# A graph-attention kernel: the aggregation of a group moves into the next step, in two halves

### Which function is being tuned?

```python
h = maximum(layernorm(x), 0)
support = (h @ weight).reshape(-1, H, D).transpose(1, 0, 2)
f1, f2 = einsum(support, u)[:, None, :], einsum(support, v)[:, :, None]
masked = leaky_relu(f1 + f2, 0.2) * adj
mask = masked != 0
m = max(where(mask, masked, -inf), axis=2)          # 0 where a row has no edge
e = where(mask, exp(masked - m), 0)
attn = e / e.sum(axis=2)                            # 0 where the sum is 0
out = einsum('hnm,hmd->hnd', attn, support)         # heads side by side
x = x + out + bias + h @ proj_w.T + proj_b
```

### What was edited?

TensorE: `offsets(g)` moves from the end of the step before to the head of its own step; `aggregate` takes one tile, and a group's two tiles are aggregated one step later, the first ahead of the edge records, the second behind the reference products. VectorE: the first word picking goes ahead of the one-hot; `output` takes one tile, the first behind the row maximum, the second behind `list_own`. ScalarE: the exponential goes ahead of clearing a ring slot. `onehotT` has three buffers where it had two. The loop of TensorE has one step more.

```diff
--- before.py
+++ after.py
@@ -154,7 +154,7 @@
         reach = sb("reach", [P, GS])
         distance = sb("distance", [P, GS, P])
         onehot = sb("onehot", [P, 2, GS, P])
-        onehotT = sb("onehotT", [P, 2, GS, P])
+        onehotT = sb("onehotT", [P, RING, GS, P])
         edge_rec = sb("edge_rec", [P, 2, GS, SENT])
         edge_slot = sb("edge_slot", [P, GS])
         slot_hot = sb("slot_hot", [P, 2, GS, SPILL])
@@ -422,7 +422,7 @@
             def row_scores(g):
                 pe.wait_ge(s_score, g + 1)
                 for b in range(groups[g][1]):
-                    mm = nc.tensor.matmul(ps_row[:, b].rearrange("p k h -> p (k h)"), onehotT[:, g % 2, b],
+                    mm = nc.tensor.matmul(ps_row[:, b].rearrange("p k h -> p (k h)"), onehotT[:, g % RING, b],
                                           score_slot[:, b].rearrange("p k h -> p (k h)"), start=True, stop=True)
                 mm.then_inc(s_row, 1)
 
@@ -432,43 +432,44 @@
                     mm = nc.tensor.matmul(ps_ref[:, b], onehot[:, g % 2, b], row_ref[:, b], start=True, stop=True)
                 mm.then_inc(s_refe, 1)
 
-            def aggregate(g):
-                first, size = groups[g]
+            def aggregate(g, b):
                 if g > 0:
-                    pe.wait_ge(s_out, first)
-                for b in range(size):
-                    pe.wait_ge(s_weighted, first + b + 1)
-                    for k in range(BLOCKS):
-                        mm = nc.tensor.matmul(ps_agg[:, b, 0:ROW], ident[:] if k < OWN else onehotT[:, g % 2, b],
-                                              gathered[:, g % RING, b, k], start=(k == 0), stop=(k == BLOCKS - 1))
-                    mm.then_inc(s_agg, 1)
+                    last, n = groups[g - 1]
+                    pe.wait_ge(s_out, last + min(b, n - 1) + 1)
+                pe.wait_ge(s_weighted, groups[g][0] + b + 1)
+                for k in range(BLOCKS):
+                    mm = nc.tensor.matmul(ps_agg[:, b, 0:ROW], ident[:] if k < OWN else onehotT[:, g % RING, b],
+                                          gathered[:, g % RING, b, k], start=(k == 0), stop=(k == BLOCKS - 1))
+                mm.then_inc(s_agg, 1)
 
             pe.wait_ge(s_staged, TILES)
-            offsets(0)
-            for g in range(G + 1):
+            for g in range(G + 2):
                 new = [t + 1 for t in picks[g] if t + 1 < TILES]
+                if g < G:
+                    offsets(g)
                 for t in new[0:1]:
                     pack_places(t)
                     for u in range(UNITS // 2):
                         pack_unit(t, u)
+                if g >= 2:
+                    aggregate(g - 2, 0)
                 if g < G:
                     edge_records(g)
-                if g > 0:
+                if 0 < g <= G:
                     row_scores(g - 1)
                 for t in new[0:1]:
                     for u in range(UNITS // 2, UNITS):
                         pack_unit(t, u)
-                if g > 0:
+                if 0 < g <= G:
                     edge_refs(g - 1)
+                if g >= 2:
+                    for b in range(1, groups[g - 2][1]):
+                        aggregate(g - 2, b)
                 for t in new[1:]:
                     pack_places(t)
                     for u in range(UNITS):
                         pack_unit(t, u)
-                if g + 1 < G:
-                    offsets(g + 1)
-                if g > 0:
-                    aggregate(g - 1)
-                if g == G:
+                if g == G + 1:
                     pe.wait_ge(s_check, 1)
                     nc.tensor.matmul(ps_list[0:1, 0:1], missed[:, 2:3], ones_f[:], start=True, stop=True)
                     nc.tensor.matmul(ps_list[0:1, 64:64 + TILES], ones_b[:], spilled[:], start=True,
@@ -592,10 +593,10 @@
             for g in range(G + 2):
                 if g < G:
                     record_edges(g)
+                if 0 < g <= G:
+                    exponential(g - 1)
                 if RING <= g + 1 < G:
                     clear(g + 1)
-                if 0 < g <= G:
-                    exponential(g - 1)
                 if g >= 2:
                     store_out(g - 2)
                 if g + 1 < G:
@@ -821,7 +822,7 @@
                 v.tensor_scalar(idx[:, g % RING, 0:size, OWN], edge_nbr[:, 0:size], -1.0, float(LAST), ALU.mult,
                                 ALU.add).then_inc(s_idx_spill, 1)
                 for b in range(size):
-                    v.tensor_scalar(onehotT[:, g % 2, b], row_no[:], rec[:, b, E_ROW:E_ROW + 1], None, ALU.is_equal)
+                    v.tensor_scalar(onehotT[:, g % RING, b], row_no[:], rec[:, b, E_ROW:E_ROW + 1], None, ALU.is_equal)
 
             def scores(g):
                 first, size = groups[g]
@@ -880,37 +881,35 @@
                     v.tensor_tensor(r, r, rows[:, :, HF:].unsqueeze(3).to_broadcast([P, BLOCKS, H, HD]),
                                     ALU.mult).then_inc(s_weighted, 1)
 
-            def output(g):
-                first, size = groups[g]
-                dve.wait_ge(s_agg, first + size)
-                after(step(v.tensor_single_scalar(denom[:, 0:size], ps_agg[:, 0:size, HF:ROW], 0.5, ALU.max)))
-                after(step(v.reciprocal(rdenom[:, 0:size], denom[:, 0:size])))
-                for b in range(size):
-                    t = first + b
-                    if t >= 4:
-                        dve.wait_ge(s_stored[t % 4], 16 * (t // 4))
-                    for h in range(H):
-                        cols = slice(h * HD, (h + 1) * HD)
-                        last = v.scalar_tensor_tensor(out_tile[:, t % 4, cols], ps_agg[:, b, cols],
-                                                      rdenom[:, b, h:h + 1], base[:, t, cols], ALU.mult, ALU.add)
-                    last.then_inc(s_out, 1)
+            def output(g, b):
+                t = groups[g][0] + b
+                dve.wait_ge(s_agg, t + 1)
+                after(step(v.tensor_single_scalar(denom[:, b], ps_agg[:, b, HF:ROW], 0.5, ALU.max)))
+                after(step(v.reciprocal(rdenom[:, b], denom[:, b])))
+                if t >= 4:
+                    dve.wait_ge(s_stored[t % 4], 16 * (t // 4))
+                for h in range(H):
+                    cols = slice(h * HD, (h + 1) * HD)
+                    last = v.scalar_tensor_tensor(out_tile[:, t % 4, cols], ps_agg[:, b, cols], rdenom[:, b, h:h + 1],
+                                                  base[:, t, cols], ALU.mult, ALU.add)
+                last.then_inc(s_out, 1)
 
             dve.wait_ge(s_based, TILES)
             list_own(0)
             for g in range(G + 2):
-                if g < G:
-                    one_hot(g)
                 n = picked
                 for at, t in enumerate(picks[g][0:1]):
                     n = pick_words(t, at)
+                if g < G:
+                    one_hot(g)
                 if 0 < g <= G:
                     scores(g - 1)
                 if g < G:
                     list_spill(g)
-                if g >= 2:
-                    output(g - 2)
                 if 0 < g <= G:
                     row_maximum(g - 1)
+                if g >= 2:
+                    output(g - 2, 0)
                 for at, t in enumerate(picks[g][1:]):
                     n = pick_words(t, at + 1)
                 if 0 < g <= G:
@@ -919,6 +918,9 @@
                     picked = split_words(picks[g][0], len(picks[g]), n)
                 if g + 1 < G:
                     list_own(g + 1)
+                if g >= 2:
+                    for b in range(1, groups[g - 2][1]):
+                        output(g - 2, b)
                 if 0 < g <= G:
                     weigh(g - 1)
                 if g == G - 1:
```

### What does the profiler show before the change?

How to read it: one execution, slowest core, us unless ns; L and a number is a source line. 1 busy time by engine, 2 the same in 40 slices (tenths; PEclk the granted TensorE clock), 3 DMA queues, 4 the chain that set the end, 5 groups by cost and what they waited for, 6 DMA issues and landing times.

```text
span 947.2 us, 11228 instructions
## 1 busy us (share of the span) xinstructions
PE 706.7 (75%) x3015; PEld 446.4 (47%) x3015; DVE 646.0 (68%) x2725; ACT 126.8 (13%) x478; POOL 538.5 (57%) x602
## 2 busy tenths in 40 slices
PE   3889999999558776687777677777767777776554
PEld 1556666666235444444444444444444444544343
DVE  4466666664467687778767777877777787776764
ACT  0223332332110000101000000100000010000010
POOL 4445445445476756557575755657575565755350
PEclk9989999999768898877989887898989789898866
DMA  8999999999999999989999998999999899999210
GB/s 307 407 385 403 404 405 406 403 403 412 339 391 334 351 401 350 398 315 400 339 368 385 349 397 317 399 340 385 368 350 399 313 397 344 398 356 339 102 48 19
DMA packets 115391, 329.82 MB, mean 348 GB/s; under 512 B 13472, under 2 KB 40274, under 8 KB 115328
## 3 DMA queue, kind: packets, MB, share of 16 engines
q1 hardware_dynamic: 79232, 277.89, 75.2%
q0 software_dynamic: 18432, 34.30, 11.0%
q10 hardware_dynamic: 17664, 16.91, 5.1%
HBM read 328.99 MB, written 16.91 MB: 365 GB/s over the span
## 4 chain that ended last, share of the span: by engine, by line
PE 43%; DVE 37%; DMA 11%; issue 3%; POOL 3%; ACT 2%; POOLq 0%; SPq 0%; DVEq 0%; ACTq 0%
PE ps_agg L442 24%; DMA att<-in_x 9%; DVE att L880 6%; PE ps_words L380 6%; DVE out_tile L894 5%; PE ps_two L380 4%; DVE cand L736 3%; PE ps_two L361 2%; PE ps_agg L361 2%; DVE codes_rest L761 2%; DVE record L762 2%; DVE stats L770 1%; DVE record L760 1%; DVE onehotT L824 1%; DVE row_max L858 1%
## 5 line engine op out<-in xcount | busy, mean ns | idle before, releaser
L665 POOL DMA_INDIRECT att<-support_table,idx x384 | 424.0, 1104 | 264.4 <-DVE idx L795 130.0
L442 PE MATMUL ps_agg<-att,ident 128*128 128x260 f32 x640 | 199.5, 471 | 48.6 <-DVE att L880 48.4
L442 PEld LDWEIGHTS ps_agg<-att,ident 128*128 128x128 f32 x640 | 149.6, 239 | 79.8 <-issue 49.0
L380 PE MATMUL ps_words<-adj_raw,pack_w 128*128 128x512 fp8e4 x640 | 171.5, 406 | 0.0
L880 DVE TENSOR_TENSOR att<-att 128x1536 f32<-128x1536 f32 x64 | 109.5, 1750 | 0.6 <-ACT att L574 0.6
L380 PEld LDWEIGHTS ps_words<-adj_raw,pack_w 128*128 128x128 bf16 x640 | 61.1, 102 | 90.0 <-issue 32.3
L380 PE MATMUL ps_two<-adj_raw,pack_w 128*128 128x512 fp8e4 x384 | 100.3, 408 | 0.0
L814 DVE TENSOR_SCALAR edge_slot<-edge_rec,edge_at 128x2 f32<-128x2 f32 (+1 forms) x34 | 8.9, 260 | 132.1 <-ACT edge_rec L568 132.1
L736 DVE MAX8 cand<-ps_words 128x8 f32<-128x128 f32 x320 | 67.2, 282 | 31.6 <-PE ps_words L380 31.6
L656 POOL COPY record<-att 128x8 f32<-128x8 f32 x64 | 14.0, 219 | 120.2 <-ACT att L516 120.2
L432 PE MATMUL ps_score<-row_ref,onehot 128*128 128x4 f32 x128 | 21.5, 271 | 77.2 <-DVE row_ref L861 77.2
(11 more groups left out here) (126 smaller groups left out, 858.0 us busy)
## 6 DMA issues: line engine op xcount, KB each, us to landing
adj_raw<-in_adj SPq DMA_DIRECT2D x256, 1024.0 KB, 10.8
support_table<-att ACTq DMA_DIRECT2D x16, 520.0 KB, 10.5
att<-in_x SPq DMA_DIRECT2D x16, 512.0 KB, 7.9
out<-out_tile ACTq DMA_DIRECT2D x64, 128.0 KB, 6.8
att<-support_table,idx POOLq DMA_INDIRECT x384, 5.8
w_all<-in_proj_wT SPq DMA_DIRECT2D x2, 128.0 KB, 5.8
w_all<-in_weight SPq DMA_DIRECT2D x2, 128.0 KB, 6.2
uv_row<-in_weight_u SPq DMA_DIRECT2D x1, 128.0 KB, 3.7
```

Source lines behind the costliest of these rows:

```text
L380: mm = nc.tensor.matmul(ps_words[buffer_of(t)][:, k * 512:(k + 1) * 512], pack_w[:, u * UT + s, :], adj_low[:, n % HELD, s, k * 512:(k + 1 ...
L442: mm = nc.tensor.matmul(ps_agg[:, b, 0:ROW], ident[:] if k < OWN else onehotT[:, g % 2, b], gathered[:, g % RING, b, k], start=(k == 0), s ...
L665: pool.indirect_dma_start(gathered[:, g % RING, b, k, :], None, table, bass.IndirectOffsetOnAxis(idx[:, g % RING, b, k:k + 1], 0), bounds_ ...
```

### How long did it take before?

| | before |
|---|---|
| median of 3 runs | 950.14 us (946.05 to 951.65) |
| the profiled execution: its time, its span | 948.89 us, 947.2 us |
| TensorE matmul busy (PE) | 706.7 us, 75% |
| VectorE busy (DVE) | 646.0 us, 68% |
| GpSimd busy (POOL) | 538.5 us, 57% |
| ScalarE busy (ACT) | 126.8 us, 13% |
| moved by DMA | 329.82 MB, 348 GB/s on average |

### Faster or slower?

The edit saved 3.8% of the run time.

| | before | after |
|---|---|---|
| median | 949.42 us (946.05 to 951.65, 8 runs) | 912.97 us (909.64 to 914.87, 8 runs) |
| the profiled execution: its time, its span | 948.89, 947.2 us | 912.67, 910.9 us |
| VectorE, TensorE matmul busy | 646.0, 706.7 us | 649.4, 728.4 us |
| moved by DMA | 329.82 MB, 348 GB/s | 329.84 MB, 362 GB/s |

The ratio is 0.9616 (95% interval 0.9598 to 0.9634): 36.5 us faster.

What follows compares the result with a forecast made beforehand. The order of VectorE and TensorE bounds a loop step, then nearly full DMA transfers limit the gain: 1.2 to 2.0 us per two steps, 15 times, some 22 us off 949.42, gives 928 us, between 908 and 945.

Steps and rivals of the forecast that it cites:

- Some 3 us of aggregation and 2 us of packing leave the way from weighing to edge records: Loop over groups: half a pack goes ahead of aggregation, the second tile's aggregation behind the reference products, shortening VectorE's wait.
- The 10.7 us from aggregation to listing: Loop before the change: VectorE can list the spill only about 10.7 us after TensorE's aggregation began.
- VectorE's picking ahead of the one-hot takes some 3 us, so its wait shrinks by 3 us a step, not 5: Loop: picking, some 3 us by counted instructions, precedes the one-hot; the 4.1 us wait for edge records shrinks by 3.
- By order alone some 36 to 38 us for two steps: Loop: what two steps, 42.0 us before, would take if only the engines' order counted.
- The transfers will not follow all the way: Loop: DMA already 0.97 busy at 367 GB/s; 15.4 MB at 378 to 385 GB/s takes 40.0 to 40.8 us.
- the 381: GB/s at 0.99 DMA busy in what the prediction called the projection stretch, used to judge the loop's reachable rate.
- In the tail I count nothing: Tail, one-tile groups, DMA 0.46 busy: weigh, aggregation and edge records stay in line, so no gain.
- It could end slower if the ring slot comes free late: Loop: later aggregation delays clearing and gathers, 0.5 us in each of 34 steps, about 965 us; slower overall 0.06.

### Why was the prediction right, and which of its terms were off?

The prediction was 928 us with a range of 908 to 945; 912.97 us lies inside, near the faster end. The direction and the mechanism were right, the size was not: 21 to 22 us were forecast, 36.5 came.

The main cause is TensorE's new order. Before, TensorE waited for VectorE's weighing, then aggregated, then packed half a tile of `adj`, and only then formed the edge records for which VectorE waited. In the changed kernel the half pack runs during the weighing, so it no longer stands between weighing and edge records. With TensorE's order of before and the new ones of VectorE and ScalarE the kernel took 981.5 us; with the half pack then put ahead of the aggregation, and both tiles still aggregated together, it took 915.35 us; the whole change takes 912.97 us. No run has TensorE's new order with the old ones of VectorE and ScalarE, so what their orders add beside it is not shown. The gain stops where it does because of the stream of `adj`: two steps went from 41.68 to 39.58 us, and the loop's transfers from 365 GB/s at a share of 0.96 to 384 GB/s at a share of 1.01. With half of that stream left out the kernel before still took 945.91 us, but the changed one 837.08 us. So the order is worth 108.8 us with half the stream left out and 36.5 us with the whole of it.

Point by point:

- **Some 3 us of aggregation and 2 us of packing leave the way from weighing to edge records.** Both are off it, but they are not worth the same. The packing part made the gain: 981.5 to 915.35 us, with faster aggregation matmuls (523 to 448 ns) in it. The second tile's aggregation behind the reference products brought 915.35 to 912.97 us, with intervals that overlap; it shows only with half the stream left out, 877.1 to 837.08 us. The 10.7 us from aggregation to listing that the forecast started from belong to the slower kind of step: the step between took 8.56 us (595.34 to 603.90), with 5.50 us of aggregation at a granted clock of 1.00.
- **VectorE's picking ahead of the one-hot takes some 3 us, so its wait shrinks by 3 us a step, not 5.** With the one-hot put first again the kernel took 914.86 us, no measurable difference, but there the stream sets the step. With half the stream left out VectorE's wait for edge records, 4.1 us a step before, is gone from the list of waits.
- **By order alone some 36 to 38 us for two steps.** With half the stream left out they took 34.72 us. The granted clock was 0.92 there, against 0.86 in the kernel before, whose engine times the estimate had used; that this makes the difference is likely, but not shown.
- **The transfers will not follow all the way: at 378 to 385 GB/s two steps take 40.0 to 40.8 us, 1.2 to 2.0 us less.** The limit was there, but this was the mis-sized term. 2.10 us came, 31.4 us in 15 pairs of steps; 15 times 1.2 to 2.0 is 18 to 30 us, of which the forecast took 22, as if about 380 GB/s were the limit. The changed kernel reached 384 GB/s, near the upper end of that range. Its ends are 367 / 0.97 and 381 / 0.99, rates as if a share of 1.00 were full, where the loop reached 1.01. With 384 in its place the sum gives 42.0 us x (1 - 367 / 384) = 1.9 us a pair, 28 us; the rest is the start, which was read from two steps and a part of the loop. The loop's mean pair, 41.68 us x 365 GB/s = 15.2 MB, takes 39.6 us at 384 GB/s, as measured. And the stretch behind the 381, 60 to 420 us, was not the projection, which does not take the first 420 us: its last matmul started at 232.89 us, so that stretch is nearly half loop. The projection itself, 60 to 220 us, moves 404 GB/s at a share of 1.03.
- **In the tail I count nothing.** From the first group of one tile to the end it fell from 74.1 to 70.6 us, 3.5 us. The step behind that group's edge records, where a group of two tiles is still aggregated, went from 19.8 us (873.09 to 892.91) to 17.3 us (840.30 to 857.63).
- **It could end slower if the ring slot comes free late.** The wait is there: from 440 to 840 us GpSimd waited 23.4 us in 9 times for the clearing. With the whole stream it did not show in the steps, since the chain there runs through `adj`. With half the stream left out the chain does go from the second tile's aggregation over the clearing and a gather of 6.89 us to VectorE in some steps, where VectorE waited 8.3 us in 8 times; that did not keep two steps from falling to 34.72 us.

The Trainium skill, in "Perfetto Trace Analysis", section "Identifying the Most-Contended Engine", calls the occupancy of the 16 DMA engines misleading and wants HBM utilization judged instead. The trace agrees about the occupancy: a share of 0.96 belonged to a kernel that became only 3.5 us faster with half its stream left out, and 1.01 to one that was held by it. The rates, 365 and 384 GB/s, lie as close together; it was the runs with half the stream left out that told the two kernels apart.

### What carries over to other kernels?

When an engine works a list in order and has to wait for another, put work that is ready into that wait, ahead of what it waits for: 2.4 us of packing moved from behind an aggregation into the wait before it was worth 66 us over some 30 steps, with the faster matmuls that came with it. A DMA share near 1 does not say whether transfers limit a kernel; leave out half the bytes, in the kernel before and in the new one, and the two times say what order alone is worth and what the stream takes back. An engine's new order is not good by itself: the new orders of VectorE and ScalarE without TensorE's were 3.4% slower than the kernel before.

### What was not expected of the hardware?

- With the share at or above 1.01 the transfers' rate was not one number: 404 GB/s in the projection (share 1.03), 384 GB/s in the loop with its gathers (share 1.01). That the gathers make the difference is likely, but no run separates it. The Trainium skill, in "DMA: Bandwidth & Descriptors", section "Where 436 GB/s comes from", gives about 358 GB/s, a stack's bandwidth divided by its two cores, as what binds transfers between HBM and SBUF. Both stretches here lie above it, in a program that runs on one core, so the measurement decides.
- The DMA share went above 1 (1.01 in the loop that the stream held, 1.03 in the projection), so 1.00 is no ceiling to divide by.
- TensorE's clock differed with the order of work. In the loop the granted clock was 0.80 with TensorE's old order beside the other engines' new ones (981.5 us), where it waited longest for the weighing, 0.86 before, and 0.84 after. With half the stream left out it was 0.92 in the changed kernel and still 0.86 in the one before. In the changed kernel eight packing matmuls took 3.38 us in a stretch at 0.55 (643.70 to 647.00 us), close to the lower level of 1.2 GHz, behind waits of 1.65 and 0.63 us, and 1.97 us in one at 1.00 (676.50 to 678.40 us), the level of 2.4 GHz, behind waits of 0.28 and 0.42 us.
